# Order of the VectorE steps in the self-attention group loop

### Which function is being tuned?

```python
def _mha(x, w, b, ow, ob):                       # L, N, D = 16, 64, 256
    qkv = x @ w.T + b
    q, k, v = jnp.split(qkv, 3, axis=-1)         # four heads of 64
    scores = jnp.einsum('nhld,nhmd->nhlm', q, k) / np.float32(np.sqrt(HD))
    attn = jax.nn.softmax(scores, axis=-1)
    o = jnp.einsum('nhlm,nhmd->nhld', attn, v).transpose(2, 0, 1, 3).reshape(L, N, D)
    return o @ ow.T + ob
y1 = _ln(x + _mha(x, in_proj_w, in_proj_b, out_proj_w, out_proj_b), ln1_g, ln1_b)
```

### What was edited?

`inverse(g + 1)` now stands ahead of `masked(g + 2)`, and `out(g)` follows in the same round of the loop in place of two rounds later. No operation is added, removed or resized, and the other engines' programs are the same.

```diff
             for g in range(2):
                 masked(g)
+            inverse(0)
             for g in range(G):
-                if g >= 2:
-                    out(g - 2)
-                inverse(g)
+                if g + 1 < G:
+                    inverse(g + 1)
                 if g + 2 < G:
                     masked(g + 2)
-            out(G - 2)
-            out(G - 1)
+                out(g)
```

### What did one profiled run look like?

How to read it: one execution, slowest core, us unless ns; L and a number is a source line. 1 busy time by engine, 2 the same in 40 slices (tenths; PEclk the granted TensorE clock), 3 DMA queues, 4 the chain that set the end, 5 groups by cost and what they waited for, 6 DMA issues and landing times. The chain is left out here.

```text
span 1525.3 us, 29127 instructions
## 1 busy us (share of the span) xinstructions
PE 1360.7 (89%) x11198; PEld 1103.0 (72%) x11198; DVE 1006.1 (66%) x2030; ACT 643.5 (42%) x1206; POOL 693.7 (45%) x586
## 2 busy tenths in 40 slices
PE   7899767679768999999999999999999983789998
PEld 3456454479757888888888888888888863457787
DVE  6998733445564778777777778777676644464454
ACT  3556213220034555555556555555555431233322
POOL 0242011120052878877797778776796441322200
PEclk9999878579959999999999999999999975899999
DMA  9998044006058677977778777977676432220000
GB/s 346 411 381 325 28 175 144 1 0 221 1 170 191 175 182 201 235 193 183 197 213 206 189 187 195 243 189 172 171 183 131 94 80 55 87 111 0 1 0 28
DMA packets 92007, 240.10 MB, mean 157 GB/s; under 512 B 13627, under 2 KB 61067, under 8 KB 89179
## 3 DMA queue, kind: packets, MB, share of 16 engines
q1 hardware_dynamic: 90142, 217.80, 50.9%
q10 hardware_dynamic: 1728, 20.45, 3.4%
HBM read 152.96 MB, written 6.40 MB: 104 GB/s over the span
## 5 line engine op out<-in xcount | busy, mean ns | idle before, releaser
L2213 DVE TENSOR_REDUCE d_top<-psum 128x1 f32<-128x400 f32 (+2 forms) x512 | 285.8, 574 | 84.2 <-PE psum L1847 76.0
L1743 POOL TENSOR_TENSOR d_ring<-d_ring 128x512 f32<-128x512 f32 x224 | 287.9, 1285 | 62.7 <-ACT d_ring L2030 44.5
L2030 ACT ACTIVATE d_ring<-psum 128x512 f32<-128x512 f32 (+1 forms) x416 | 229.8, 594 | 157.5 <-PE psum L1865 124.9
L1865 PEld LDWEIGHTS psum<-d_queries,d_stack 100*128 100x128 f32 (+1 forms) x1664 | 206.0, 189 | 42.7 <-issue 26.7
L1865 PE MATMUL psum<-d_queries,d_stack 100*128 100x128 f32 (+1 forms) x1664 | 225.3, 276 | 10.6 <-DVE d_queries L2228 7.7
L1847 PE MATMUL psum<-d_stack,d_queries 96*128 96x400 f32 (+1 forms) x512 | 203.6, 401 | 8.2 <-DVE d_top L2213 4.3
L1831 PE MATMUL psum<-d_wv,d_rowsT 128*128 128x256 f32 (+1 forms) x1248 | 206.9, 283 | 0.0
L1831 PEld LDWEIGHTS psum<-d_wv,d_rowsT 128*128 128x128 f32 (+1 forms) x1248 | 192.9, 186 | 2.0 <-issue 0.5
L1672 POOL TENSOR_TENSOR d_rowsT<-d_raw,d_rowsT 128x768 fp32r<-128x768 f32 (+2 forms) x62 | 117.8, 1901 | 154.4 <-ACT d_rowsT L2001 154.4
L1821 PE MATMUL psum<-d_rowsT,d_wk 128*128 128x384 f32 (+2 forms) x768 | 160.1, 358 | 3.3 <-POOL d_rowsT L1672 1.6
L1881 PE MATMUL psum<-d_ring,d_val 128*32 128x128 f32 (+1 forms) x3328 | 145.5, 283 | 1.8 <-ACT d_ring L2030 1.8
(11 more groups left out here) (411 smaller groups left out, 2195.2 us busy)
## 6 DMA issues: line engine op xcount, KB each, us to landing
d_stack<-d_stage SPq DMA_DIRECT2D x384, 200.2 KB, 4.2
a_cT<-ctxT_dram SPq DMA_DIRECT2D x14, 1601.0 KB, 12.4
a_cR<-ctx_rows_dram ACTq DMA_DIRECT2D x12, 1664.0 KB, 10.9
moe_w<-moe_w_dram SPq DMA_DIRECT2D x16, 1024.0 KB, 9.9
d_rowstd<-row_stds_dram SPq DMA_DIRECT2D x16, 801.0 KB, 6.7
d_raw<-ctxT_dram SPq DMA_DIRECT2D x32, 384.0 KB, 7.6
d_room<-ctx_rows_dram SPq DMA_DIRECT2D x12, 896.0 KB, 5.8
d_room<-ctx_rows_dram SPq DMA_DIRECT2D x12, 768.0 KB, 5.6
```

Source lines behind the costliest of these rows:

```text
L1743: pool.tensor_tensor(sums[:, 0, m, :], first, ring[:, slot_of(u, m, c), :], ALU.add)\
L1865: last = pe.matmul(ps[0:w, S_BANK + (m + c) % 2, j * P:(j + 1) * P], stack[0:STACKED, m, j, c * P:c * P + w], queries[0:STACKED, m, j, :], ...
L2030: act.activation(ring[0:w, slot_of(u, m, c), :], ps[0:w, S_BANK + (m + c) % 2, :], ACT.Exp)\
L2213: dve.tensor_reduce(top[:, m, v:v + 1], ps[:, M_BANK + v % 2, 0:min(w, S - s0)], X, ALU.max)\
```

### How fast was the old version?

| | |
|---|---|
| median of three runs | 1528.92 us (1526.22 to 1531.62) |
| profiled execution | 1527.12 us |
| its span | 1525.3 us |
| PE, DVE, ACT, POOL busy over the span | 89%, 66%, 42%, 45% |

### What was expected?

The prediction took a ring of waits, with no engine full, to bound the loop. Five steps give 5.75 us, the last group some 0.7, together 6.4, and the clock 1 more: 1521.5 us, range 1517.0 to 1526.0.

### Did it help?

The kernel now needs 0.71% less time.

The changed kernel takes 1518.73 us, the median of nine runs, against 1528.92 for the kernel before. The ratio of the runs is 0.9929 with a 95% interval of 0.9909 to 0.9949, so it is faster by 0.5 to 0.9%; the quotient of the two medians, 0.9933, lies within it. The prediction was 1521.5 us, in a range of 1517.0 to 1526.0.

A forecast was written before the change was run, and what follows sets the result against it.

The forecast's parts named there:

- The ring: In the loop, a reciprocal starts 3.6 us after its sums, behind a later group's mask that waits for TensorE's scores.
- The first round: The loop's first round, which fills the pipeline, stays as it is.
- The length of a round: One group's round in the loop: 5.0 us before, 3.85 us after, of which some 0.2 us for hand-overs.
- What bounds the new round: In the changed loop, ScalarE's own order, 3.85 us; the mask fits into the 2 us of copy, values and copy.
- The five rounds behind the first: In the loop after its first round, five steps shrink by 1.15 us each, 5.75 us.
- The clock: If TensorE's clock rises in some groups, the values and the projection shrink too: 1 us more, an estimate.
- The tail: At the loop's end, the last group's reciprocal no longer comes late: some 0.7 us more, an estimate.
- All of it on the path: The loop's gain of 6.4 us counts in full, because the projection waits for the last group.
- The way to the other side: Behind the loop, TensorE's clock falls differently and gives back over 6 us: 1533 us; slower by over 0.3% had chance 0.03.

### Why was the prediction right, and which of its steps missed?

The main cause of the gain is that a reciprocal no longer waits on VectorE behind the mask of a later group. Moving the reciprocal alone gave a ratio of 0.9927 (0.9897 to 0.9957), as much as the whole change's 0.9929 (0.9909 to 0.9949); moving the copy alone gave 1.0007 (0.9985 to 1.0029).

- **The ring, as forecast: right.** The prediction read that the sums of a group ended 3.6 us before the reciprocal that used them, with a mask in between that waited for TensorE's scores. After the change VectorE's waits before the mask fell from 20.0 to 2.2 us in the loop. Of that, 8.1 us came back as its wait for the sums (1.7 to 9.8), now as part of a shorter ring; the rest, 9.7 us, is about what the loop lost, 9.39. The Trainium skill, "TensorE: Matmul & The Clock Gate", section "Architectural detail: the array is 16× 32×32, not 1× 128×128", says that ScalarE and VectorE are strictly first in, first out. The trace agrees: the reciprocal's input was there at 276.14 us, and it started at 279.76.
- **The first round stays: right.** From the first reciprocal to the exponentials of the third group it is 5.18 us before (249.74 to 254.92) and 5.18 after (249.99 to 255.17).
- **The length of a round: mis-sized, old and new.** The prediction took 5.0 us for an old round. That is a mean over six groups, of which one ran at the higher clock and took 4.21 us (259.99 to 264.20); at the lower clock a round took 5.19. For the new round it added ScalarE's exponentials, a copy, the values matmuls, a second copy and 0.2 us of hand-overs to 3.85 us (its terms give 3.86). At the lower clock a round took 3.54. ScalarE's records overlap: its copy starts 1.55 us after the exponentials do (255.17 to 256.72), before the record of the last sum ends, and the next exponentials start 0.17 us after its last copy starts (258.54 to 258.71), though that copy's record is 0.28 us long. So 0.2 us for hand-overs had to be left out, and 0.1 more.
- **What bounds the new round: right at the lower clock only.** The prediction saw ScalarE's own order as the ring that is left, with the mask fitting into it. In the round of 3.54 us the maxima behind the mask did end 0.31 us ahead of the next exponentials (258.40 and 258.71). At the higher clock the exponentials started 0.03 to 0.04 us after the maxima ended, in each of the last three rounds (for one, 268.56 and 268.59). There the ring ran over the reciprocal, the mask and the maxima, a reading of start times that no experiment tests.
- **The five rounds behind the first: more than forecast.** From the third group's exponentials to the last group's it is 24.76 us before (254.92 to 279.68) and 16.63 after (255.17 to 271.80), so 8.13 us less. Five rounds of 3.54 would have taken 17.70: by this estimate the order gave 7.06 us, where the prediction had 5.75. The split depends on the clock: with unused matmuls that kept TensorE at 1.00 in both orders, the same five rounds were 4.84 us apart (20.88 and 16.04).
- **The clock: right in size, in part by luck.** By the same estimate the other 1.07 us came from TensorE's clock, which rose to 1.00 after the first rounds; the prediction added 1 us. But it counted on the values matmuls and the projection, and the projection gave nothing: it took 10.15 us before and 10.12 after. That the order and not the clock is the main cause is shown at equal clock: with TensorE at 1.00 in both orders, the whole loop took 32.61 us in the old order and 26.52 in the new, of which some 0.9 us is the old order's larger number of unused matmuls.
- **The tail: mis-sized, and for the wrong reason.** From the last exponentials to the projection it is 8.04 us before (279.68 to 287.72) and 6.78 after (271.80 to 278.58): 1.26 us less, where the prediction had some 0.7, because the last group's reciprocal would no longer come late. It had not come late: it started 1.68 us after that group's exponentials before (279.68 to 281.36) and 1.68 after (271.80 to 273.48). Late was the reciprocal of the group ahead (279.76), and with it that group's values matmuls. They started 3.22 us after the last group's exponentials before (282.90) and 2.18 after (273.98), which is 1.04 us of the 1.26. The remaining 0.2 us is these matmuls at a clock that was higher in part: the next turn followed them after 1.06 us before and 0.85 after.
- **All of it on the path: right.** The sum is 8.13 + 1.26 = 9.39 us, and the projection starts 9.14 us earlier (287.72 to 278.58, the stretch ahead having come out 0.25 us longer in that execution). The span is 8.9 us shorter. By the ratio the runs give 10.9 us, with 7.8 to 13.9 as its interval. The forecast gain of 7.4 us lies just under it: the terms that missed were all too small, and none made up for another.
- **The way to the other side did not come in this change.** The prediction's strongest rival was a clock that falls differently behind the loop and gives the gain back. In the projection the clock was 0.70 before and after, and from the first expert matmul to the end it was 1185.9 and 1186.2 us. Such differences do occur: that last stretch took 1190.0 us with the reciprocal alone moved, 1183.8 with the copy alone moved, and 1190.2 and 1189.3 with unused matmuls in the old and the new order. These are one execution each, so whether the kernel or the execution made them is not shown.

### What carries over to other kernels?

On an engine that runs in program order, look at each instruction that starts long after its input was ready, and at what stands ahead of it: here a reciprocal of 0.18 us, held behind a mask that waited for another engine, set a ring of 5.19 us a group. The late instruction's own row can show no wait at all, as here: the wait stood at the mask. Put the short step that feeds others ahead of the step that waits, and sum the new ring from start times, since records of one engine can overlap. Then look for the ring again at the other clock level: here its start times point to another engine there.

### What did the runs show of the hardware?

The same steps ran at either clock level, 1.2 or 2.4 GHz. In the kernel before, TensorE was busy for 6.41 of 10 us from 269 to 279 us at a granted clock of 0.50; after the change it was busy for 5.25 of 9.50 us from 264 to 273.5 at 1.00, having come from a stretch in which it was busy for 8.68 of 9.10 us. The kernel before also had one round at the higher clock (260 to 264 us, 0.89 in the mean) and then fell back to 0.50. The Trainium skill, "TensorE: Matmul & The Clock Gate", part "The HAM clock gate", describes two levels, with the lower one as the default that activity lifts, and a moment of change that differs between runs. The trace agrees on the two levels. The two kernels with the new place of the reciprocals came to mean clocks of 0.75 and 0.81 in the loop; as they differ in the place of the copy, it is not shown that this is a difference between runs. Nor is it shown what made the clock rise or fall.

Matmuls whose results nobody reads shortened the old kernel by 0.4% (0.2 to 0.6%): they stood in TensorE's waits, its granted clock in the loop was 1.00 in place of 0.54, the loop fell from 37.98 to 32.61 us, and the projection behind it from 10.15 to 7.14 us.

At the higher clock a round of the new order takes 3.21 us, and it stays at 3.20 to 3.21 with TensorE kept busy by unused matmuls. The timeline of the kernel after, 267 to 269 us:

```profile
267.06 0.18 DVE L1130 RECIPROCAL m_inv<-m_total 128x4 f32<-128x4 f32 x1 [1.32 <-ACT m_prob L1085]
267.16 0.68 DVE L1118 SCALAR_TENSOR_TENSOR m_s<-psum,pb 128x512 f32<-128x512 f32 x1
...
267.87 0.69 DVE L1122 TENSOR_REDUCE m_negmax<-m_s 128x4 f32<-128x512 f32 x1
...
268.29 0.28 ACT L1095 ACTIVATE m_oT<-psum 128x128 f32<-128x128 f32 x1 [0.77 <-PE psum L1051]
...
268.59 0.40 ACT L1085 ACTIVATE m_prob<-m_s,m_negmax 128x128 f32<-128x128 f32 x1
```

VectorE's maxima end at 268.56 and the record of ScalarE's copy at 268.57, and the next exponentials start at 268.59. The copy need not be over for that: in the round of 3.54 us the exponentials started 0.17 us after the copy's start, which would be 268.46 here, an estimate. So the maxima end last, by some 0.1 us. A faster matmul alone would then have next to nothing to give in this round; no run tests that.
